# Attention experts: softmax sums made sixteenfold by the value product and split off by a transfer, the quotient on GpSimd, and an order of work for each engine and queue

### What does this kernel compute?

```python
B, S, E, H, Dh, NE, TOP_K = 4, 512, 256, 16, 16, 8, 2
h = relu(layernorm(x @ rW1.T + rb1) * ln_g + ln_b)
probs = softmax(h @ rW2.T + rb2)
tp, ti = top_k(probs, TOP_K)
gates = (one_hot(ti, NE) * (tp / tp.sum(-1, keepdims=True))[..., None]).sum(-2)
for qw, qb_, kw, kb_, vw, vb_, ow, ob_, g in experts:            # 8 of them
    q, k, v = (heads(x @ w.T + b) for w, b in ((qw, qb_), (kw, kb_), (vw, vb_)))
    p = softmax(einsum('bhqd,bhkd->bhqk', q, k) * scale)
    o = einsum('bhqk,bhkd->bhqd', p, v)
    out += (merge(o) @ ow.T + ob_) * g[..., None]
```

### Which lines change?

The value tile now has 16 columns of ones per head, each beside a column of values, so that the product gives 32 rows per head: value, sum, value, sum. A transfer from the evacuated block puts values and sums side by side in `nd`, 64 partitions for each block of four heads. VectorE takes the reciprocal of the sums (128 partitions x 512, twice per pair), GpSimd multiplies and adds the value bias, and the result is already in the layout of the output product: `turn_out` and `turn_norm` are gone. ScalarE writes a projection once (`raw`); GpSimd makes its high part by a copy, which ScalarE had written before, and the low part as before. The list of steps is written out anew, with steps of its own for each engine and for the queue, so that an engine's own steps stand where they suit that engine; five `attend` steps of a pair lie in the round before. All routing steps up to the choice of experts stand before the first `maxima` step.

```diff
-PLAN = {
-    0: (("values", -1, 13), ("turn_out", -1, 2),),
-    1: (("values", -1, 14),),
-    2: (("values", -1, 15),),
-    3: (("evacuate", -1, 3),),
-    4: (("project_v", 1, 0, 0),),
-    5: (("project_v", 1, 0, 1),),
-    7: (("project_v", 1, 0, 2), ("project_v", 1, 0, 3),),
-    9: (("turn_out", -1, 3),),
-    10: (("values", 0, 0),),
-    11: (("turn_norm", -1, 1),),
-    13: (("values", 0, 1),),
-    14: (("project", 2, 0, 0),),
-    15: (("project", 2, 0, 1), ("project", 2, 0, 2),),
-    17: (("project", 2, 0, 3),),
-    20: (("values", 0, 2), ("add", -1, 0, 0), ("add", -1, 0, 1),),
-    21: (("add", -1, 0, 2),),
-    22: (("add", -1, 0, 3),),
-    25: (("values", 0, 3), ("evacuate", 0, 0), ("row_max", 0, 1),),
-    27: (("values", 0, 4),),
-    28: (("turn_out", 0, 0),),
-    29: (("values", 0, 5),),
-    30: (("project_v", 1, 1, 0),),
-    31: (("project_v", 1, 1, 1),),
-    32: (("project_v", 1, 1, 2), ("project_v", 1, 1, 3),),
-    33: (("values", 0, 6),),
-    34: (("add", -1, 1, 0), ("add", -1, 1, 1),),
-    35: (("add", -1, 1, 2), ("add", -1, 1, 3),),
-    37: (("values", 0, 7), ("evacuate", 0, 1),),
-    38: (("project", 2, 1, 0), ("project", 2, 1, 1),),
-    40: (("project", 2, 1, 2), ("project", 2, 1, 3),),
-    43: (("values", 0, 8), ("project", 2, 2, 0),),
-    44: (("project", 2, 2, 1),),
-    46: (("project", 2, 2, 2),),
-    47: (("project", 2, 2, 3),),
-    49: (("values", 0, 9),),
-    50: (("turn_out", 0, 1),),
-    53: (("row_max", 1, 0),),
-    54: (("values", 0, 10),),
-    55: (("turn_norm", 0, 0),),
-    56: (("values", 0, 11),),
-    58: (("evacuate", 0, 2), ("project", 2, 3, 0), ("project", 2, 3, 1),),
-    61: (("project", 2, 3, 2), ("project", 2, 3, 3),),
-    62: (("values", 0, 12),),
-}
+PLAN = (
+    ("move_max", 0, 0), ("move_out", -1, 2),
+    ("maxima", 0, 31), ("max_split", 0, 1), ("project_v", 1, 0, 0), ("project_v", 1, 0, 1), ("project_v", 1, 0, 2),
+    ("project_v", 1, 0, 3),
+    ("maxima", 1, 0), ("attend", 0, 5),
+    ("maxima", 1, 1), ("values", 0, 0), ("attend", 0, 6),
+    ("maxima", 1, 2), ("values", 0, 1), ("values_taken", 1, 0), ("attend", 0, 7),
+    ("maxima", 1, 3), ("attend", 0, 8), ("row_max", 0, 1),
+    ("maxima", 1, 4), ("attend", 0, 9), ("values", 0, 2), ("attend", 0, 10), ("project_high", 1, 0), ("invert", -1, 1),
+    ("maxima", 1, 5), ("values", 0, 3),
+    ("maxima", 1, 6), ("max_taken", 0, 1), ("evacuate", 0, 0),
+    ("maxima", 1, 7), ("attend", 0, 11), ("project", 2, 2, 0), ("project", 2, 2, 1), ("project", 2, 2, 2),
+    ("project_taken", 2, 2), ("project", 2, 2, 3), ("attend", 0, 12), ("attend", 0, 13),
+    ("maxima", 1, 8), ("project", 2, 3, 0), ("project", 2, 3, 1), ("project", 2, 3, 2), ("project", 2, 3, 3),
+    ("attend", 0, 14),
+    ("maxima", 1, 9), ("attend", 0, 15), ("values", 0, 4), ("project_taken", 2, 3), ("values", 0, 5),
+    ("maxima", 1, 10), ("move_split", 1, 1), ("attend", 0, 16),
+    ("maxima", 1, 11), ("values", 0, 6), ("norm", -2, 0),
+    ("maxima", 1, 12), ("attend", 0, 17), ("project_v", 1, 1, 0), ("project_v", 1, 1, 1), ("project_v", 1, 1, 2),
+    ("project_v", 1, 1, 3), ("values_taken", 1, 1), ("split_low", 1, 0),
+    ("maxima", 1, 13), ("attend", 0, 18), ("values", 0, 7), ("norm", -2, 1), ("evacuate", 0, 1),
+    ("maxima", 1, 14), ("move_out", -1, 3), ("attend", 0, 19), ("project_high", 1, 1), ("move_max", 0, 1),
+    ("maxima", 1, 15), ("add", -1, 0, 0), ("add", -1, 0, 1), ("add", -1, 0, 2), ("add", -1, 0, 3), ("attend", 0, 20),
+    ("attend", 0, 21), ("move_out", 0, 0), ("added_up", -1, 0),
+    ("maxima", 1, 16), ("values", 0, 8), ("split_low", 1, 1), ("max_split", 1, 0), ("add", -1, 1, 0), ("invert", 0, 0),
+    ("add", -1, 1, 1), ("attend", 0, 22),
+    ("maxima", 1, 17), ("attend", 0, 23), ("add", -1, 1, 2), ("add", -1, 1, 3), ("attend", 0, 24),
+    ("maxima", 1, 18), ("values", 0, 9), ("move_out", 0, 1),
+    ("maxima", 1, 19), ("attend", 0, 25), ("added_up", -1, 1), ("attend", 0, 26), ("values", 0, 10),
+    ("project_high", 1, 2), ("attend", 0, 27),
+    ("maxima", 1, 20), ("values", 0, 11), ("row_max", 1, 0),
+    ("maxima", 1, 21), ("max_taken", 1, 0), ("evacuate", 0, 2), ("attend", 0, 28),
+    ("maxima", 1, 22), ("project", 3, 0, 0), ("split_low", 1, 2), ("project", 3, 0, 1), ("project", 3, 0, 2),
+    ("project", 3, 0, 3), ("attend", 0, 29),
+    ("maxima", 1, 23), ("attend", 0, 30), ("values", 0, 12), ("project_high", 1, 3),
+    ("maxima", 1, 24), ("attend", 0, 31), ("values", 0, 13), ("attend", 1, 0), ("project_taken", 3, 0),
+    ("maxima", 1, 25),
+    ("maxima", 1, 26), ("values", 0, 14), ("attend", 1, 1),
+    ("maxima", 1, 27), ("project", 3, 1, 0), ("project", 3, 1, 1), ("attend", 1, 2),
+    ("maxima", 1, 28), ("project", 3, 1, 2), ("project", 3, 1, 3), ("attend", 1, 3), ("move_split", 2, 0),
+    ("maxima", 1, 29), ("project_taken", 3, 1), ("evacuate", 0, 3), ("load_qk", 2, 0), ("split_low", 1, 3),
+    ("maxima", 1, 30), ("values", 0, 15), ("attend", 1, 4),
+)
+ROUTE_BEFORE = {("project", 0, 2, 0): [("route_hidden", None, b) for b in range(B)],
+                ("maxima", 0, 0): [("route_norm", None, None)] + [("route_turn", None, b) for b in range(B)]
+                + [("route_logits", None, None)] + [("route_pick", None, i) for i in range(PICKS)]}
+for b in range(B):
+    ROUTE_BEFORE["maxima", 0, 2 + b] = [("route_gates", None, b)]
+for j in range(T // 2):
+    ROUTE_BEFORE["maxima", 0, 6 + 2 * j] = [("route_bias", None, j)]
...
-        parts = sc.sb("parts", [P, 4, 2, S], F32R)
+        parts = sc.sb("parts", [P, 2, 2, S], F32R)
         raw = sc.sb("raw", [P, 2, S])
-        vs = [sc.sb(f"vs{i}", [P, TB, HE, DH + 1]) for i in range(2)]
+        vs = [sc.sb(f"vs{i}", [P, TB, HE, DH, 2]) for i in range(2)]
         prob = sc.sb("prob", [P, TB, G4, S])
         out_sb = sc.sb("out_sb", [P, S])
-        rinv = sc.sb("rinv", [P, TB, G4])
-        on = sc.sb("on", [P, TB, D])
+        nd = [sc.sb(f"nd{c}", [P, 2, S]) for c in range(KC)]
...
+            def move_out(r, m, g):
+                if m >= 1 and g % 2 == 0:
+                    r.wait(normed, row_count, m - 1, g // 2)
+                r.wait(out_taken, sum_count, m, g)
+                sp.dma_start(nd[g // 2][HALF * (g % 2):HALF * (g % 2 + 1), :, :], out_sb[:]).then_inc(out_moved, 16)
...
-                    last = nc.tensor.matmul(OUT[32 * j:32 * j + DH + 1, :], vs[m % 2][:, k, G4 * g + j, :],
-                                            prob[:, k, j, :], start=k == 0, stop=k == TB - 1)
+                    last = nc.tensor.matmul(OUT[32 * j:32 * (j + 1), :],
+                                            vs[m % 2][:, k, G4 * g + j, :, :].rearrange("p d a -> p (d a)"), prob[:, k, j, :], start=k == 0, stop=k == TB - 1)
...
-            def turn_out(r, m, g):
-                shared(r, "turn_out", m, g)
-                r.wait(out_taken, sum_count, m, g)
-                for q in range(TB):
-                    last = nc.tensor.transpose(SH[:, q * P:(q + 1) * P], out_sb[:, q * P:(q + 1) * P], t.ident)
...
-            def turn_norm(r, m, c):
-                shared(r, "turn_norm", m, c)
-                r.wait(normed, lambda m: sum_count(m, 2 * c + 1), m)
-                for q in range(TB):
-                    last = nc.tensor.transpose(SH[:, q * P:(q + 1) * P], on[:, q, c * P:(c + 1) * P], t.ident)
...
-            def project(r, m, a, i):
-                if i < PIECES - 1:
-                    return
+            def project_taken(r, m, a):
                 r.wait(misc_made, misc_count, m, "project", a)
-                if m >= 1:
-                    r.wait(qk_moved[a // 2], moved_count, m - 1)
+                r.wait(low_ready, lambda m: project_count(m, a) - 2, m)
                 w = a % 2
                 bias = wqk[:, 4 * KC * P + w * KC + a // 2:4 * KC * P + w * KC + a // 2 + 1]
-                nc.scalar.activation(parts[:, a, 0, :], SH, ACT.Identity, bias=bias).then_inc(high_ready, 1)
-                r.wait(low_ready, lambda m: project_count(m, a) - 2, m)
                 nc.scalar.activation(raw[:, a % 2, :], SH, ACT.Identity, bias=bias).then_inc(raw_ready, 1)
-            def project_v(r, m, half, i):
...
-                if m * NG + g >= 1:
-                    pm, pg = divmod(m * NG + g - 1, NG)
-                    r.wait(misc_made, lambda x: misc_count(x, "turn_out", pg), pm)
+                r.wait(out_moved, lambda m: 16 * (sum_count(m, g) - 1), m)
                 nc.scalar.copy(out_sb[:], OUT).then_inc(out_taken, 1)
-            def turn_norm(r, m, c):
-                if m == 0 and c == 0:
-                    act.wait_ge(vb_in, 16)
-                r.wait(misc_made, misc_count, m, "turn_norm", c)
-                nc.scalar.activation(onT[:, c, :], SH, ACT.Identity, bias=vb[:, m // B, c:c + 1])\
-                    .then_inc(turned_taken, 1)
-            Rounds(act, {"attend": attend, "project": project, "project_v": project_v, "row_max": row_max,
...
-            def turn_out(r, m, g):
```

(165 more changed lines are left out.)

10 lines of the change are left out of this document (1 added, 9 removed).

### What does the profiler show before the change?

The page is one execution under the profiler, slowest core; times in us unless marked ns, Lnnn a source line. Parts: engine busy times, 40 slices in busy tenths (PEclk is TensorE's granted clock), DMA queues, the critical chain, the costliest instruction groups (busy, mean ns, idle before and its releaser), DMA issues. The chain is left out here.

```text
span 2596.2 us, 34647 instructions
## 1 busy us (share of the span) xinstructions
PE 2464.1 (95%) x13524; PEld 1204.3 (46%) x13524; DVE 1686.8 (65%) x2271; ACT 1563.5 (60%) x1962; POOL 244.6 (9%) x192
## 2 busy tenths in 40 slices
PE   6977999999999999999999999999999999867999
PEld 3764444444444444444444444444444443346788
DVE  5756666666767666666676677666667677377332
ACT  2421466666666666666666666666666666735543
POOL 2410000000000000000000000000000000003000
PEclk9987799999999999999999999999999999979999
DMA  1005244444343444444433434333443333010000
GB/s 64 1 24 69 37 58 62 58 55 57 59 54 51 68 54 59 54 67 54 53 50 62 55 51 54 59 55 51 54 59 50 51 50 50 2 49 1 1 17 17
DMA packets 71009, 123.04 MB, mean 47 GB/s; under 512 B 15160, under 2 KB 15552, under 8 KB 70464
## 3 DMA queue, kind: packets, MB, share of 16 engines
q1 hardware_dynamic: 70848, 120.83, 32.5%
HBM read 15.92 MB, written 2.10 MB: 7 GB/s over the span
## 5 line engine op out<-in xcount | busy, mean ns | idle before, releaser
L1256 DVE TENSOR_REDUCE experts_nmx<-ps 128x2 f32<-128x1024 f32 x1024 | 1240.2, 1223 | 547.6 <-PE ps L1062 535.5
L1195 ACT ACTIVATE experts_prob<-ps 128x1024 f32<-128x1024 f32 x1024 | 1039.6, 1027 | 536.5 <-PE ps L1074 534.3
L1092 PE MATMUL ps<-experts_prob,experts_vs 128*17 128x512 f32 x4096 | 538.7, 598 | 1.0 <-ACT experts_out_sb L1238 1.0
L1062 PE MATMUL ps<-experts_ks,experts_qs 48*128 48x512 f32 x2048 | 489.6, 474 | 17.7 <-DMA experts_ks<-experts_parts 11.3
L1074 PE MATMUL ps<-experts_qs,experts_ks 50*128 50x512 f32 x2048 | 483.0, 469 | 16.2 <-DVE experts_nmx L1256 14.8
L1074 PEld LDWEIGHTS ps<-experts_qs,experts_ks 50*128 50x128 f32 x2048 | 191.8, 184 | 357.9 <-issue 272.7
L1062 PEld LDWEIGHTS ps<-experts_ks,experts_qs 48*128 48x128 f32 x2048 | 194.4, 187 | 331.4 <-issue 272.9
L1388 POOL TENSOR_TENSOR experts_parts<-experts_raw,experts_parts 128x512 fp32r<-128x512 f32 x128 | 163.6, 1278 | 1818.6 <-ACT experts_raw L1210 1465.0
L1127 PE MATMUL ps<-main_xnT,expert_weights_wqk 128*128 128x256 f32 x1024 | 316.3, 417 | 3.4 <-ACT experts_raw L1210 3.4
L1127 PEld LDWEIGHTS ps<-main_xnT,expert_weights_wqk 128*128 128x128 f32 x1024 | 167.8, 190 | 133.6 <-issue 94.5
L1139 PE MATMUL ps<-expert_weights_wv,main_xnT 128*128 128x256 f32 x512 | 167.4, 431 | 0.0
(11 more groups left out here) (184 smaller groups left out, 1688.3 us busy)
## 6 DMA issues: line engine op xcount, KB each, us to landing
experts_qs<-experts_parts SPq DMA_DIRECT2D x384, 128.0 KB, 4.4
experts_ks<-experts_parts SPq DMA_DIRECT2D x384, 128.0 KB, 6.8
expert_weights_wqk<-in_e_qk SPq DMA_DIRECT2D x8, 514.0 KB, 3.5
experts_qs<-experts_nm SPq DMA_DIRECT2D x256, 8.0 KB
main_x<-in_x SPq DMA_DIRECT2D x4, 512.0 KB, 6.1
expert_weights_wv<-in_e_v SPq DMA_DIRECT2D x8, 256.0 KB, 7.0
expert_weights_wo<-in_e_o SPq DMA_DIRECT2D x8, 256.0 KB, 2.7
out_x<-main_x SPq DMA_DIRECT2D x4, 512.0 KB, 2.6
```

The costliest lines, as they stand in the source:

```text
L1062: last = nc.tensor.matmul(pair_of("maxima", m, a)[:, j, :], qs[m % 2][rows, slot, q * P:(q + 1) * P], ks[m % 2][rows, slot, :], start=True ...
L1092: last = nc.tensor.matmul(OUT[32 * j:32 * j + DH + 1, :], vs[m % 2][:, k, G4 * g + j, :], prob[:, k, j, :], start=k == 0, stop=k == TB - 1)
L1195: nc.scalar.activation(prob[:, k, 2 * p:2 * p + 2, :], pair_of("attend", m, a), ACT.Exp, scale=DH ** -0.5)\
L1256: nc.vector.tensor_reduce(nmx[:, q, :, slot], pair_of("maxima", m, a), AX.X, ALU.max, negate=True)\
```

### How fast was the old version?

| what | value |
|---|---|
| median of 3 runs | 2604.75 us (2603.06 to 2606.2) |
| profiled execution: its own time, span | 2597.95 us, 2596.2 us |
| TensorE busy (PE) | 2464.1 us, 95% |
| VectorE busy (DVE) | 1686.8 us, 65% |
| ScalarE busy (ACT) | 1563.5 us, 60% |
| GpSimd busy (POOL) | 244.6 us, 9% |
| 62.7 us in the middle of the expert stage (1062.70 to 1125.40): PE, DVE, ACT, POOL busy | 62.38, 43.56, 42.17, 5.11 us |
| the same stretch: granted TensorE clock, DMA share | 1.00, 0.41 |
| 195 to 260 us (start of the expert stage): PE busy, granted clock | 46.92 of 65 us, 0.71 |

### What did the forecast say?

TensorE was taken to bound the expert stage at about 62.7 us per pair; 8.5 us saved, less about 1 us of stall per reciprocal, gives near 56.2: 6.5 less, 32 times, 208 us, so 2,395 us, between 2,335 and 2,470.

### Faster or slower?

Slower: a run takes 2.9% more time than it did.

The change makes the kernel slower: 2678.19 us as the median of 4 runs (2674.93 to 2688.17) against 2605.1 us before; the ratio is 1.0288, with a 95% interval of 1.026 to 1.0316. The prediction was 2,395 us.

A forecast was written before the change was run, and what follows sets the result against it.

The forecast's parts named there:

- What TensorE loses: Expert stage: work leaving TensorE in three terms, 8.5 us per pair, which leaves TensorE about 54 us.
- six groups of transposes: Expert stage, per pair: four turn_out and two turn_norm groups go, each delaying next work about 0.59 us; 3.5 us.
- fewer groups of projections and output products: Expert stage, per pair: 10 groups instead of 22, some 0.2 us for each group saved; 2.4 us.
- fewer breaks in the runs of scores: Expert stage, per pair: score products broken up about 25 times instead of 42, some 0.15 us each; 2.6 us.
- About 1 us of stall for each: Expert stage: each of a pair's two reciprocals stalls about 1 us, with only three score slots to bridge it.
- The block's length: VectorE, twice per pair: a reciprocal of 512 columns takes an estimated 3.7 us, at about 7 ns a column.
- VectorE at 48 of 54 us: Expert stage, per pair: VectorE loses 2.7 us of turn_out work and gains 7.4, about 48 of 54 us.
- The transfer of the sums should stay hidden: Expert stage: moving the sums, like GpSimd and ScalarE, should stay hidden; no size given.
- The routing in one block before the first maxima: Start of the kernel: the moved routing changes the start by at most 15 us either way.
- The rival for a slower end: TensorE waits out reciprocals (3.7 us twice), transfers hold sum bank (0.6 four times); longer start, about 2,660 us; slower 0.06.

### Why was the prediction wrong?

**The main cause.** TensorE got less to do, as forecast, but VectorE, which works in the order of its list, could no longer hand back the three slots of PSUM for the scores in time. Two things held it: the reciprocals of 512 columns, 3.35 us each, and twice per expert the sums of the exponentials, which came late because the queue that moves them stood in front of a load of weights. In the expert stage TensorE's idle time rose from 24 to 273 us. The runs put prices on the two: with only the two loads of weights moved to the end of the round (of one pair's work) the kernel took 2572.1 us, with only the reciprocal cut to 16 of its 512 columns (so that most of the division is left out) 2499.3 us, with both 2384.5 us, against 2678.2 us for the change and 2605.1 us before. The reciprocals are worth 179 to 188 us, the held-up queue 106 to 115. How much of the first price is the length of one block and how much VectorE's work as a sum is only in part shown: with the loads moved and each reciprocal cut into four parts, nothing left out, the kernel took 2515.5 us, 57 us less than with the loads moved alone. That kernel is some 89 us faster than the one before the change.

**What TensorE loses: right.** The prediction put it at 8.5 us per pair: six groups of transposes, fewer groups of projections and output products, fewer breaks in the runs of scores. With the two delays taken away, TensorE's busy time in the stage was 1708.8 us against 1971.5 before, 8.2 us per pair, and that kernel took 2384.5 us, where the prediction had named 2,395. That these two times are so close is partly chance: the forecast held 2 us of stall at the reciprocals of each pair, 64 us in all, and that kernel, nearly without them, lost time elsewhere, 32 us of it in waits for the weights of queries and keys, each with a lower clock behind it.

**"About 1 us of stall for each" reciprocal: too little.** This is the first step that failed: the prediction let the three slots cover all but 1 us of each of the two reciprocals of a pair. The block's length was nearly right (3.7 us estimated, 3.35 measured). But the stall of TensorE is 1.53 us at one reciprocal of the pair and 2.4 to 3 us at the other, together more than 4 us and not 2. VectorE at 48 of 54 us, as an average, looked as if there were room; the average says nothing of a block that lasts longer than three slots can bridge. The run with the same division in four parts bears this out for the waits: VectorE's work was the same as with the loads moved alone, and TensorE's waits for it fell from 136.2 to 46.7 us. The time fell by 57 us only, while about 55 us of waits for an exponential came up elsewhere.

**"The transfer of the sums should stay hidden": false.** This is the second step that failed: the prediction gave no reason for it, and did not look at the transfer's place in the queue. The transfer itself took 4.1 us as a median, but here it waited for what its queue waited for. In front of the load of value weights the queue stood, in one instance, from about 1274 to 1290 us, then issued twelve transfers of parts, and VectorE stood 14.33 us and TensorE 16.32 us for sums that ScalarE had evacuated by 1284.4 and that the queue sent at 1299.25. Neither load was urgent: with both moved to the end of the round TensorE waited for neither of them; the 14.2 us of waits for a load that this run showed were for the weights of queries and keys.

**The clock: left out.** This is the third step: the prediction counted a stall at its own length. Behind the 16.32 us stall the granted clock is 0.50 for four more microseconds of work, in the changed kernel:

```profile
1295.70:1312.00 16.30, 0.02 (x2) 0.00 (x0) 4.45 (x3) 0.59 (x1) 5.05 (x5) 0.60 0.71 90
1312.00:1316.00 4.00, 3.96 (x10) 2.81 (x10) 2.24 (x2) 1.02 (x1) 2.92 (x3) 0.50 0.22 30
1316.00:1330.00 14.00, 14.00 (x87) 7.18 (x86) 8.60 (x8) 10.32 (x12) 1.28 (x1) 1.00 0.00 0
```

0.50 is the lower of its two levels, 1.2 GHz. Over the stage the same TensorE records took 1813.8 us in the changed kernel and 1708.8 without the delays: 105 us went to the clock (0.90 against 0.97 as the mean of the stage), beside 249 us more of idle time. A dip did not grow with its stall: moving the loads, which turns the long stalls into short ones, saved 101 us of idle time and only 8 us of busy time; cutting the reciprocals to 16 columns as well, which takes the short ones away, saved another 97 us of each. The Trainium skill, TensorE: Matmul & The Clock Gate, Part 1, says that the throttled state is the default and that activity releases it; the rows above agree. It also says, of the warm-up of a run of matmuls, that for modelling the ramp penalty is below 1% of a typical span; here the clock falls again behind stalls, two in every pair, and the cost is 105 of 2086.6 us, or 5%, so the measurement decides.

**What did not matter.** The routing in one block before the first maxima: the first exponential comes at 280.6 us before and 281.1 us after. The value product with 32 columns per head instead of 17: 1.00 us from start to start against 0.98. GpSimd, busy for 19% of the span, held nothing but the last output product, once, for 11 us.

**The rival for a slower end: near in number, not in its terms.** The prediction also named about 2,660 us, if TensorE waited out both reciprocals of a pair in full, 3.7 us each, and the four transfers held the PSUM bank of the sums. The time came near that, 2678.2 us, by other terms: the stalls were 1.53 and 2.4 to 3 us, and the rest went to the held-up queue and the clock.

The sum, in the stage: 263 us of TensorE's work gone, 105 us of it given back to the clock, 249 us of new idle time, which makes 91 us more, as measured between the two stretches of the profiled executions.

### What carries over to other kernels?

When work moves from the engine that sets the time to one that hands it buffers, compare the longest single instruction of that engine with the time that the buffers in between can bridge, not only its busy share. Before a transfer that an in-order engine waits for goes into a queue, look at every wait that stands in front of it there: a prefetch that nobody needs yet belongs behind it. And a short stall of TensorE may cost as much again in its clock, so many short ones are dearer than their sum. The Trainium skill, Perfetto Trace Analysis, section "Optimizing Scalar/DVE Operations", says that breaking up instructions that cause bubbles on other engines, though their own engine is not saturated, may help; the reciprocal in four parts agrees, with 57 us. An engine that needs all the parts may lose some of it again: there GpSimd stood 230.6 us for them, where it had stood 98.3 for the whole reciprocals.

### What was not expected of the hardware?

The same stall does not always lower the clock. Behind the one of 1.53 us that ends at 1337.79 us the granted clock stayed at 1.00; behind another one of 1.53 us, at 1600.97 us in the same execution, it fell to 0.50:

```profile
1338.00:1340.00 2.00, 2.00 (x16) 0.64 (x14) 1.47 (x2) 0.01 (x1) 0.00 (x0) 1.00 1.07 128
...
1601.00:1603.00 2.00, 2.00 (x14) 0.81 (x16) 1.27 (x2) 0.00 (x0) 0.00 (x0) 0.95 1.06 124
1603.00:1605.00 2.00, 2.00 (x12) 0.29 (x10) 1.96 (x3) 1.64 (x2) 0.00 (x0) 0.50 1.06 122
1605.00:1607.00 2.00, 2.00 (x16) 0.66 (x12) 0.39 (x1) 0.93 (x2) 0.00 (x0) 0.70 1.03 118
1607.00:1609.00 2.00, 2.00 (x19) 0.85 (x11) 1.26 (x2) 1.27 (x3) 0.39 (x1) 1.00 0.01 0
```

Behind the second one the dip comes only after TensorE has taken up its work again, where behind the stall of 16.32 us the clock was low from the first. On GpSimd a product of two tensors of 512 columns took 1,271 ns, and the addition of one value per partition, with one tensor less to read, 1,562 ns.
